# Normalised rows of two fronts and three tails made by ScalarE instead of VectorE, in a Mamba and mixture-of-experts kernel

## The chip, the cores and the metric

One core of a Trainium2 chip runs the kernel. The metric is the device time of one launch in microseconds, smaller is better. A difference of more than about 0.3% can be told from no change.

## What is computed

The input x has 4 sequences (b = 0 to 3) of 512 rows of 128 numbers, in fp32. The reference, cut to what matters here:

```python
def _layernorm(x, g, b): return (x - mean(x)) * rsqrt(var(x) + eps) * g + b
# block 1, on the layer-normed x (so two norms follow each other)
h = _layernorm(_layernorm0(x), ln_gamma, ln_beta)
xin, z = split(h @ in_proj_w.T)
xc  = silu(causal_conv4(xin) + conv_b)
dt, B, C = split(xc @ x_proj_w.T);  dt = softplus(dt @ dt_proj_w.T + dt_proj_b)
state[s] = exp(dt * A[s]) * state[s] + dt * xc * B[s]          # 16 states, a scan over 512 rows
y = (sum_s state[s] * C[s] + xc * D) * silu(z)
x = x + _layernorm0(x) + y @ out_proj_w.T
# block 2, on the layer-normed x: one expert of 8 for each row
e = argmax(xn @ centroids.T);  alpha = sigmoid(max affinity)
x = x + xn + alpha * (relu(xhat_e @ w1[e].T + b1[e]) @ w2[e].T + b2[e])
```

A layer norm needs (x - mean) * r for each row, with the row's mean and r as two numbers of a partition. The change is about who makes these products.

## The kernel before, in words

Rows lie on the 128 partitions, four blocks (TB = 4) of 128 for a sequence. Inner channels lie on partitions too (NC = 2 halves of 128). The body is 64 **steps** n = 16 b + s, one for each sequence b and state s. In a step ScalarE makes dA (`decay`, L1005, two activations of 128x512), VectorE makes dBu into PSUM (`inject`, L1269, two products of 128x512) and scans both halves (`scan`, L1282), GpSimd multiplies with C (`read_out`, L1545, two products called hC) and TensorE adds the result up into psY (`sum_state`, L695). In the odd steps from the fourth of a sequence on, sequence 0 left out (19, 21 and so on; `by_token`), the dBu of the step comes from TensorE instead: ScalarE weighs dtuT (`weigh`, L1030, four activations of 128x256) and TensorE transposes (`turn_dBu`, L688); VectorE injects only in the even steps. TensorE also spreads B over the partitions ahead of each inject (`spread_B`, L659).

All other work is on an **agenda**, a list of items for each step, written by hand in the tables FRONT, TAIL and TAIL_LAST as an offset from the start of the sequence's steps. Each engine walks through the same agenda in order and issues its share of each item; semaphores order the engines among each other. ScalarE issues in step n first `decay(n + 2)`, then `weigh(n + 2)` where that is due, then its items of step n. TensorE issues the spread or the transposes for step n + 1, the sum of step n - 2, then its items. VectorE puts its items between the inject and the scan of the next step that has an inject (in the by-token part, the items of two steps together); below that place is called the slot before a scan. GpSimd issues `read_out(n)` and then its items, among them `front_add` (L1535, offset 12) and `front_dtu` (L1521, offset 13), each one product of 128x1024.

The **front** of a sequence prepares it, during the steps of the sequence before. Its first items are `front_moments` (VectorE, bn_stats, bn_aggr and two small products, L1175 to L1181), `front_root` (ScalarE, log and exp of eight numbers), `front_norm` (VectorE: four linked products of the Newton step `newton`, L1186 to L1189, then xh = (x - mean) * r as four tensor_scalar of 128x128, L1202, and two small products for the residual, L1204 and L1206), and `front_turn` (TensorE transposes xh, L595; ScalarE copies it to hT, L929). The fronts of sequences 2 and 3 have all of these on the agenda; those of 0 and 1 make xh ahead of the steps. `front_res` (ScalarE, L919) makes the residual of the same shape, four activations with scale and bias of a row.

The **tail** of a sequence ends it, during the steps of the next: yz is transposed and projected, `tail_moments`, `tail_root` and `tail_norm` do the second norm, with xe made by four tensor_scalar (L1325) as in front_norm. Then `tail_xeT` (TensorE transposes xe, L744; ScalarE copies it, L1043), `tail_aff` (TensorE's products with the centroids, L751), `tail_choose` (VectorE, L1332 to L1347: the argmax), `tail_rank` (TensorE) and `tail_place` (VectorE) give each row its slot; `route` follows, and the rows are scattered to DRAM and read back as tiles of one expert. Tails 0, 1 and 2 start at steps 19, 35 and 51. From step 49 on the agenda has expert tiles too: `tile_turn`, `tile_up` and `tile_down` on TensorE and ScalarE (L792, L801, L819; L1054, L1063, L1076), and the 37 tiles go on after step 63, when there are no scans. Tail 3 is after the last step and has its own table.

Items of one table entry follow each other in a step in the order of the tables. What ScalarE, for one, does for `tail_xeT(b)` therefore stands behind `decay(n + 2)` and `weigh(n + 2)` of the step it is filed under.

The functions:

## Time and profile before

| | us |
|---|---|
| runs shown | 404.74, 403.35, 404.47 |
| median | 404.47 |
| profiled execution, whole time | 402.74 |
| span of the profiled execution, first to last instruction | 401.0 |
| VectorE busy in it | 309.3 |
| ScalarE busy | 261.6 |
| TensorE busy with matmuls | 302.1 |
| GpSimd busy | 247.0 |

A row of a timeline gives the start in us from the start of the span, the time of the group in us, engine, line of the kernel, operation, output and inputs by the program's names, shapes, how many instructions are merged, and in brackets how long the engine sat idle before it and what ended the idle time. DVE is VectorE, ACT ScalarE, PE TensorE's matmuls, POOL GpSimd. Durations of successive instructions overlap a little, so the cost of a group in line is read from its start to the start of what follows.

### The profile page before, as it was taken

To read this page: it belongs to the slowest core of one execution; us is meant where nothing else is said; L and a number is where in the kernel's file an instruction comes from. 1 tells how busy PE (TensorE), PEld (TensorE's weight loads), DVE (VectorE), ACT (ScalarE), POOL (GpSimd) and SP (SyncE) were. 2 spreads that over 40 slices of the span, in tenths; PEclk is the share of its full clock that TensorE was granted. 3 is DMA by queue.
4 is the path that set the end of the run, shared out by engine and by line. 5 is a ranking of instruction groups with operands and counts; after the bars stand their busy time and mean duration, and the time that the engine had idled before them with its cause. 6 is when DMAs were issued, how large, how long until landed. Compare 5 with 4: busy or idle time off the path is not lost.

```text
span 401.0 us, 6658 instructions
## 1 busy us (share of the span) xinstructions
PE 302.1 (75%) x1890; PEld 241.9 (60%) x1890; DVE 309.3 (77%) x635; ACT 261.6 (65%) x551; POOL 247.0 (62%) x228
## 2 busy tenths in 40 slices
PE   7954885845599687457987725579999899888991
PEld 5512454535476565345666424368889799877991
DVE  7459999786988999999689998855698996561321
ACT  4478376497657948845597765519998756554670
POOL 6036676838575466766644849996166667667642
PEclk9985997687989958886996868669999999998997
DMA  6939422211322112121212221185233353345310
GB/s 182 335 125 239 106 79 63 74 35 43 78 78 81 29 56 81 27 78 53 63 53 47 59 63 40 53 253 191 81 108 131 129 162 112 104 139 165 136 64 3
DMA packets 34864, 40.07 MB, mean 100 GB/s; under 512 B 3957, under 2 KB 20203, under 8 KB 34828
## 3 DMA queue, kind: packets, MB, share of 16 engines
q1 hardware_dynamic: 31851, 36.89, 30.8%
q0 software_dynamic: 1904, 2.35, 2.0%
q10 hardware_dynamic: 1072, 0.40, 0.4%
q8 instruction: 17, 0.28, 0.3%
q14 instruction: 20, 0.16, 0.1%
HBM read 25.03 MB, written 6.14 MB: 78 GB/s over the span
## 4 chain that ended last, share of the span: by engine, by line
PE 42%; DVE 24%; issue 13%; ACT 12%; DMA 3%; POOL 3%; SPq 0%; DVEq 0%; ACTq 0%; POOLq 0%
DVE hs_room L1282 10%; PE psY L695 7%; DVE psX L1269 6%; PE psU L801 5%; PE psF L819 4%; PE psY L819 4%; ACT dA L1005 3%; PE psB L801 3%; PE psF L610 2%; ACT dBuT L1030 2%; POOL hC_room L1545 2%; PE psU L610 2%; PE psB L659 1%; PE psF L583 1%; DMA w1s<-w_raw 1%
## 5 line engine op out<-in xcount | busy, mean ns | idle before, releaser
L1545 POOL TENSOR_TENSOR hC_room<-hs_room,Cb 128x512 f32<-128x512 f32 x127 | 158.2, 1270 | 89.5 <-DVE hs_room L1282 88.5
L1282 DVE TENSOR_TENSOR_SCAN hs_room<-dA,psX 128x512 f32<-128x512 f32 x108 | 126.3, 1201 | 2.3 <-PE psX L688 1.7
L695 PE MATMUL psY<-ident,hC_room 128*128 128x128 f32 x512 | 80.0, 309 | 8.6 <-POOL hC_room L1545 8.6
L695 PEld LDWEIGHTS psY<-ident,hC_room 128*128 128x128 f32 x512 | 70.2, 161 | 14.7 <-POOL hC_room L1545 10.4
L1005 ACT ACTIVATE dA<-room,Aneg 128x512 f32<-128x512 f32 x64 | 42.5, 713 | 20.9 <-DVE hs_room L1282 19.4
L1005 ACT ACTIVATE dA<-dt,Aneg 128x512 f32<-128x512 f32 x64 | 42.6, 719 | 9.0 <-DVE hs_room L1282 7.9
L659 PE MATMUL psB<-parts,pick 96*128 96x512 bf16 x44 | 19.3, 440 | 28.9 <-DVE psX L1269 21.7
L1269 DVE TENSOR_TENSOR psX<-room,psB 128x512 f32<-128x512 f32 x50 | 31.8, 679 | 8.7 <-PE psB L659 8.7
L1063 ACT ACTIVATE hh<-psU,w1s 128x128 f32<-128x128 f32 x104 | 29.6, 370 | 12.0 <-PE psU L801 11.9
L1030 ACT ACTIVATE dBuT<-dtuT,BT 128x256 f32<-128x256 f32 x80 | 33.9, 496 | 0.5 <-PE psX L688 0.5
L1571 POOL DMA_INDIRECT out_dram<-room,token x26 | 26.5, 1020 | 11.4 <-issue 6.4
L1269 DVE TENSOR_TENSOR psX<-dtu,psB 128x512 f32<-128x512 f32 x38 | 24.3, 683 | 11.0 <-PE psB L659 10.9
L1054 ACT ACTIVATE xsT<-psF,w1s 128x128 f32<-128x128 f32 x37 | 17.0, 460 | 22.0 <-PE psF L792 11.1
L801 PE MATMUL psU<-xsT,w1s 128*128 128x128 f32 x208 | 27.7, 276 | 1.6 <-ACT xsT L1054 1.6
L801 PEld LDWEIGHTS psU<-xsT,w1s 128*128 128x128 f32 x208 | 25.5, 192 | 2.4 <-ACT xsT L1054 2.2
L659 PEld LDWEIGHTS psB<-parts,pick 96*128 96x128 bf16 x44 | 4.7, 107 | 36.8 <-issue 33.3
L688 PE MATMUL psB<-ident,dBuT 128*128 128x128 f32 x80 | 14.9, 317 | 14.5 <-ACT dBuT L1030 11.1
L819 PE MATMUL psF<-w_raw,hh 128*128 x176 | 25.5, 288 | 0.0
L688 PEld LDWEIGHTS psB<-ident,dBuT 128*128 128x128 f32 x80 | 10.9, 163 | 22.2 <-ACT dBuT L1030 16.9
L1282 DVE TENSOR_TENSOR_SCAN hs_room<-dA,psB 128x512 f32<-128x512 f32 x20 | 23.9, 1194 | 0.3 <-issue 0.3
L1557 POOL DMA_INDIRECT x_tiles<-xe,slot x16 | 15.8, 988 | 12.3 <-issue 5.8
L688 PE MATMUL psX<-ident,dBuT 128*128 128x128 f32 x80 | 13.9, 301 | 12.4 <-DVE hs_room L1282 12.3
(261 smaller groups left out, 585.1 us busy)
## 6 DMA issues: line engine op xcount, KB each, us to landing
Cb<-c_rows SPq DMA_DIRECT2D x64, 256.0 KB, 3.3
w1s<-w_raw SPq DMA_DIRECT2D x37, 259.0 KB, 2.4
w_raw<-in_L_ffn_w_dram SPq DMA_DIRECT2D x16, 256.0 KB, 6.0
x_tiles<-xe SPq DMA_DIRECT2D x7, 264.0 KB, 6.7
room<-x_tiles SPq DMA_DIRECT2D x5, 264.0 KB, 3.5
xt<-in_L_attn_x_dram SPq DMA_DIRECT2D x3, 256.0 KB, 3.9
x_tiles<-xe SPq DMA_DIRECT2D x3, 198.0 KB, 6.9
hs_room<-x_tiles SPq DMA_DIRECT2D x2, 264.0 KB, 3.6
```

The source lines that it names most:

```text
L659: pe.matmul(psB[:, :], pick[:, s:s + 1].broadcast_to([3 * BC, P]), parts[b % 2][:, :], start=True, stop=True).then_inc(S["Bb_mm"], 1)
L688: t = pe.transpose(dBu_bank(n, c)[:, j * P:(j + 1) * P], dBuT[:, j, c, :], ident[:, :])
L695: t = pe.matmul(psY[:, j, c * P:(c + 1) * P], src[:, c, j * P:(j + 1) * P], ident[:, :], start=first and j % 2 == 0 and c == 0, stop=True, ...
L801: t = pe.matmul(up_bank(m)[:, j * P:(j + 1) * P], w1s[m % STAGES][:, j * P:(j + 1) * P], xsT[m % 2][:, :], start=(j == 0), stop=(j == NF - ...
L819: t = pe.matmul(down_rows(m), hh[m % 2][:, j, :], w2T[:, bass.ds(expert[m], 1), j, :], start=False, stop=(j == NF - 1))
L1005: act.activation(dA[n % AHEAD][:, c, :], dt[b % 2][:, c, :], ACT.Exp, scale=Aneg[:, c, s:s + 1])\
L1030: t = act.activation(dBuT[:, j, :, :], dtuT[:, :, j, :], ACT.Copy, scale=BT[b % 2][:, j, s:s + 1])
L1063: act.activation(hh[m % 2][:, j, :], up_bank(m)[:, j * P:(j + 1) * P], ACT.Relu, bias=w1s[m % STAGES][:, F + j:F + j + 1]).then_inc(S["rel ...
L1269: dve.tensor_tensor(dBu_bank(n, c)[:, :], dtu[b % 2][:, c, :], psB[:, :], ALU.mult).then_inc(S["dBu_ok"], 1)
L1282: dve.tensor_tensor_scan(hs[n % AHEAD][:, c, :], dA[n % AHEAD][:, c, :], dBu_bank(n, c)[:, :], 0.0, ALU.mult, ALU.add).then_inc(S["h_ok"], 1)
L1545: pool.tensor_tensor(hC[n % AHEAD][:, c, :], hs[n % AHEAD][:, c, :], Cb[n // PAIR % RING][:, n % PAIR, :], ALU.mult).then_inc(S["hC_ok"], 1)
L1571: pool.indirect_dma_start(out=out_rows, out_offset=bass.IndirectOffsetOnAxis(ap=token[g][:, i:i + 1], axis=0), in_=ys[g][:, i, :], in_offs ...
```

## The change

VectorE no longer makes xh in fronts 2 and 3, nor xe in tails 0, 1 and 2. It makes the product -mean * r of each row (bx, bxe; one instruction of 128x4) and ScalarE computes r * x + (-mean * r) with Identity, scale and bias from a row's numbers, four activations of 128x128. For this the agenda gets two items: `front_xh` at offset -2 and `tail_xe` at offset 5, where `tail_xeT` was. `front_moments`, `front_root` and `front_norm` go from offsets -3, -2, -1 to -5, -4, -3, and `tail_xeT` from 5 to 6, into the step of `tail_aff` and `tail_choose`. Fronts 0 and 1 and tail 3 stay as they are.

```diff
@@ -126,6 +126,8 @@
         yy = sb("yy", [P, 2, TB])
         sc1 = sb("sc1", [P, TB])
         sc2 = sb("sc2", [P, TB])
+        bx = sb("bx", [P, TB])
+        bxe = sb("bxe", [P, TB])
         xh = sb("xh", [P, TB, DM])
         xres = [sb(f"xres{i}", [P, TB, DM]) for i in range(2)]
         hT = sb("hT", [P, PADL + L])
...
@@ -271,7 +273,7 @@
 
             return (psF[0], psF[0]) if b < B - 1 else (psX[0], psX[1])
 
-        FRONT = (("front_moments", -3), ("front_root", -2), ("front_norm", -1), ("front_turn", 0), ("front_conv0", 1),
+        FRONT = (("front_moments", -5), ("front_root", -4), ("front_norm", -3), ("front_xh", -2), ("front_turn", 0), ("front_conv0", 1),
                  ("front_conv1", 2), ("front_conv2", 3), ("front_conv3", 4), ("front_silu", 5), ("front_z", 5),
                  ("front_xproj", 6), ("front_uD", 6), ("front_low", 7), ("front_dt", 9),
                  ("front_parts", 8), ("front_abs", 9), ("front_exp", 10), ("front_rounding", 11), ("front_res", 11),
@@ -279,7 +281,7 @@
                  ("turn_dtu", 15))
 
         TAIL = (("tail_turn0", 0), ("tail_turn1", 1), ("tail_proj", 2), ("tail_moments", 2), ("tail_root", 3),
-                ("tail_norm", 4), ("tail_xeT", 5), ("tail_aff", 6), ("tail_choose", 6),
+                ("tail_norm", 4), ("tail_xe", 5), ("tail_xeT", 6), ("tail_aff", 6), ("tail_choose", 6),
                 ("tail_gate", 7), ("tail_rank", 7), ("tail_sigm", 8), ("tail_place", 8))
         TAIL_LAST = (("tail_turn0", 0), ("tail_turn1", 0), ("tail_proj", 1), ("tail_moments", 1), ("tail_root", 2),
                      ("tail_norm", 2), ("tail_xeT", 4), ("tail_aff", 5), ("tail_choose", 5), ("tail_gate", 5),
@@ -910,6 +912,22 @@
             def tail_root(b):
                 root(vv2, lny[1], yy2, S["vv2_ok"], S["y2_ok"], b)
 
+            def front_xh(b):
+
+                act.wait_ge(S["bx_ok"], b - 1)
+                act.wait_ge(S["hT_mm"], b)
+                for j in range(TB):
+                    act.activation(xh[:, j, :], xt[b % 2][:, j, :], ACT.Identity,
+                                   bias=bx[:, j:j + 1], scale=rs[:, 1, j:j + 1]).then_inc(S["xh_ok"], 1)
+
+            def tail_xe(b):
+
+                act.wait_ge(S["bxe_ok"], b + 1)
+                for j in range(TB):
+                    t = act.activation(xe[b][:, j, 0:DM], x1[:, j, :], ACT.Identity,
+                                       bias=bxe[:, j:j + 1], scale=rs2[:, 1, j:j + 1])
+                t.then_inc(S["xe_ok"], 1)
+
             def front_res(b):
 
                 act.wait_ge(S["stat_ok"], b + 1)
@@ -1077,8 +1095,8 @@
                                scale=row[:, GATE:GATE + 1], bias=row[:, SHIFT:SHIFT + 1]).then_inc(S["ys_ok"], 1)
 
             have = dict(turn_B=turn_B, turn_dtu=turn_dtu, tail_turn0=lambda b: tail_yzT(b, 0), tail_turn1=lambda b: tail_yzT(b, 1),
-                        tail_root=tail_root, tail_xeT=tail_xeT,
-                        tail_gate=tail_gate,
+                        tail_root=tail_root, tail_xe=tail_xe, tail_xeT=tail_xeT,
+                        tail_gate=tail_gate, front_xh=front_xh,
                         tile_turn=tile_turn, tile_up=tile_up, tile_down=tile_down,
                         turn_expert=expert_weights,
                         front_root=front_root, front_res=front_res, front_turn=front_hT,
@@ -1198,9 +1216,13 @@
                 if b:
                     dve.wait_ge(S["xres_ok"], b)
                     dve.wait_ge(S["hT_mm"], b)
-                for j in range(TB):
-                    dve.tensor_scalar(xh[:, j, :], xt[b % 2][:, j, :], mv[:, j, 0:1], rs[:, 1, j:j + 1],
-                                      ALU.subtract, ALU.mult).then_inc(S["xh_ok"], 1)
+                if b > 1:
+                    dve.scalar_tensor_tensor(out=bx[:, :], in0=mv[:, :, 0], scalar=-1.0, in1=rs[:, 1, :],
+                                             op0=ALU.mult, op1=ALU.mult).then_inc(S["bx_ok"], 1)
+                else:
+                    for j in range(TB):
+                        dve.tensor_scalar(xh[:, j, :], xt[b % 2][:, j, :], mv[:, j, 0:1], rs[:, 1, j:j + 1],
+                                          ALU.subtract, ALU.mult).then_inc(S["xh_ok"], 1)
                 dve.scalar_tensor_tensor(out=sc2[:, :], in0=mv[:, :, 0], scalar=-1.0, in1=rs[:, 0, :],
                                          op0=ALU.mult, op1=ALU.mult)
                 dve.tensor_scalar(sc1[:, :], rs[:, 0, :], 1.0, None, ALU.add).then_inc(S["stat_ok"], 1)
@@ -1319,7 +1341,13 @@
                 link(dve.tensor_tensor(nr[:, 1, :], rs2[:, 0, :], nr[:, 0, :], ALU.mult))
                 if b == 0:
                     dve.wait_ge(S["tiles_zero"], 16 * sum(len(c) for c in CHUNKS))
+                if b < B - 1:
+                    dve.scalar_tensor_tensor(out=bxe[:, :], in0=mv2[:, :, 0], scalar=-1.0, in1=rs2[:, 1, :],
+                                             op0=ALU.mult, op1=ALU.mult)
                 dve.tensor_tensor(xe[b][:, :, SCALE], nr[:, 1, :], nr[:, 0, :], ALU.add)
+                if b < B - 1:
+                    dve.tensor_copy(xe[b][:, :, SHIFT], mv2[:, :, 0]).then_inc(S["bxe_ok"], 1)
+                    return
                 dve.tensor_copy(xe[b][:, :, SHIFT], mv2[:, :, 0])
                 for j in range(TB):
                     t = dve.tensor_scalar(xe[b][:, j, 0:DM], x1[:, j, :], mv2[:, j, 0:1], rs2[:, 1, j:j + 1],
```

## Rows read from the trace of the kernel before

**Rows 1.** busy time of the engines over the span, from the page

```profile
PE 302.1 (75%) x1890; PEld 241.9 (60%) x1890; DVE 309.3 (77%) x635; ACT 261.6 (65%) x551; POOL 247.0 (62%) x228
```

**Rows 2.** timeline of ScalarE: start, us, engine, line, operation, tiles, count, idle before

```profile
85.20 1.63 ACT L919 ACTIVATE xres<-xt,sc 128x128 f32<-128x128 f32 x4
```

**Rows 3.** timeline of VectorE around front 2, same columns

```profile
94.03 1.29 DVE L1269 TENSOR_TENSOR psX<-room,psB 128x512 f32<-128x512 f32 x2 [3.46 <-PE psB L659]
95.23 0.86 DVE L1175 BATCH_NORM_STATS2 bst<-xt 128x6 f32<-128x128 f32 x4
...
96.86 2.33 DVE L1282 TENSOR_TENSOR_SCAN hs_room<-dA,psX 128x512 f32<-128x512 f32 x2
...
103.70 0.49 DVE L1186 TENSOR_TENSOR rs<-yy 128x8 f32<-128x8 f32 x1
...
104.83 1.11 DVE L1202 TENSOR_SCALAR xh<-xt,mv,rs 128x128 f32<-128x128 f32 x4
105.86 0.15 DVE L1204 SCALAR_TENSOR_TENSOR sc<-mv,rs 128x4 f32<-128x4 f32 x1
```

**Rows 4.** timeline of TensorE around front 2

```profile
92.48 1.09 PE L583 MATMUL psF<-ident,w_raw 128*128 128x128 f32 x4 [6.27 <-ACT w_raw L895]
```

**Rows 5.** timeline of GpSimd around front 2

```profile
94.12 2.36 POOL L1521 TENSOR_TENSOR dtu<-dt,room 128x1024 f32<-128x1024 f32 x1
```

**Rows 6.** timeline of VectorE around front 3

```profile
161.36 2.32 DVE L1282 TENSOR_TENSOR_SCAN hs_room<-dA,psX 128x512 f32<-128x512 f32 x2
...
167.00 0.86 DVE L1175 BATCH_NORM_STATS2 bst<-xt 128x6 f32<-128x128 f32 x4
...
168.31 0.49 DVE L1180 TENSOR_SCALAR vv<-mv 128x4 f32<-128x4 f32 x1
168.84 1.18 DVE L1181 SCALAR_TENSOR_TENSOR vv<-vv,mv 128x4 f32<-128x4 f32 x1
...
175.59 0.45 DVE L1186 TENSOR_TENSOR rs<-yy 128x8 f32<-128x8 f32 x1
176.07 1.20 DVE L1187 TENSOR_TENSOR rs<-rs,vv 128x8 f32<-128x8 f32 x1
```

**Rows 7.** timeline of GpSimd around front 3

```profile
165.20 2.35 POOL L1535 TENSOR_TENSOR room<-room 128x1024 f32<-128x1024 f32 x1
167.51 2.49 POOL L1545 TENSOR_TENSOR hC_room<-hs_room,Cb 128x512 f32<-128x512 f32 x2
169.97 2.35 POOL L1521 TENSOR_TENSOR room<-room 128x1024 f32<-128x1024 f32 x1
```

**Rows 8.** timeline of ScalarE in tail 0

```profile
144.16 1.33 ACT L1005 ACTIVATE dA<-dt,Aneg 128x512 f32<-128x512 f32 x2 [1.72 <-DVE hs_room L1282]
145.41 1.69 ACT L1030 ACTIVATE dBuT<-dtuT,BT 128x256 f32<-128x256 f32 x4
```

**Rows 9.** timeline of TensorE, affinities of tails 0 and 1

```profile
146.12 1.72 PE L751 MATMUL psF<-vec,yzT 128*128 128x8 f32 x8
...
219.59 0.95 PE L751 MATMUL psF<-vec,yzT 128*128 128x8 f32 x8
```

**Rows 10.** timeline of VectorE, start of choose in tail 0

```profile
147.87 0.19 DVE L1332 TENSOR_TENSOR aff<-psF,nr 128x32 f32<-128x32 f32 x1 [0.21 <-PE psF L751]
```

**Rows 11.** timeline of ScalarE in tail 2

```profile
297.64 0.60 ACT L1043 ACTIVATE yzT<-psF 128x512 f32<-128x512 f32 x1
...
299.70 1.70 ACT L1030 ACTIVATE dBuT<-dtuT,BT 128x256 f32<-128x256 f32 x4
301.30 1.12 ACT L1063 ACTIVATE hh<-psU,w1s 128x128 f32<-128x128 f32 x4
302.29 0.47 ACT L1054 ACTIVATE xsT<-psF,w1s 128x128 f32<-128x128 f32 x1
```

**Rows 12.** timeline of TensorE, affinities of tail 2

```profile
302.08 0.96 PE L751 MATMUL psF<-vec,yzT 128*128 128x8 f32 x8
```

**Rows 13.** timeline of VectorE, start of choose in tail 2

```profile
303.08 0.19 DVE L1332 TENSOR_TENSOR aff<-psF,nr 128x32 f32<-128x32 f32 x1 [1.37 <-PE psF L751]
```

More of the change, by code:

```diff
@@ L232, in build @@
                 hot16_ok rank_mm slot_ok te_ok xsT_mm xsT_ok up_mm relu_ok down_mm ys_ok gate_ok
-                stat_ok xh_ok xres_ok hT_mm hT_ok conv_mm u_ok uD_ok z_mm zs_ok xp_mm low_ok rest_ok parts_ok
+                stat_ok bx_ok bxe_ok xh_ok xres_ok hT_mm hT_ok conv_mm u_ok uD_ok z_mm zs_ok xp_mm low_ok rest_ok parts_ok
                 dt_mm av_ok rv_ok zz_ok ww_ok lw_ok nc_ok dt_ok dtu_ok
```

## Prediction

> **What bounds the kernel now.** I read the page's busy table first. VectorE is busy 309.3 of 401.0 us, ScalarE 261.6 [rows 1]: VectorE is the fullest but no engine is full over the whole span, so the stretches of the five changed places decide. I went through VectorE's timeline, then ScalarE's, TensorE's and GpSimd's of the same stretches. What to see: between 94 and 245 us VectorE has hardly an idle line. Each step is two products into PSUM (inject, L1269, or a TensorE transpose in their place), two scans (L1282), and between them the vector items of the agenda, in line. An instruction taken out there starts the next scan earlier, unless TensorE or ScalarE is late. After 265 us, with the expert tiles running, VectorE waits for TensorE and ScalarE several times.
>
> Two facts decide the rest. First, small instructions of VectorE are held while GpSimd works. At 168.31 a product of four numbers took 0.49 us and at 168.84 one took 1.18, where 0.15 is what such a product takes undisturbed (105.86) [rows 3]; they end at 168.8 and 170.0 [rows 6], where GpSimd's two products that began at 167.51 (1.25 us each) end [rows 7]. At 176.07 L1187 took 1.20 in the same way [rows 6]. Each time one linked VectorE instruction gets through between two of GpSimd's, because its successor comes 0.2 us later, when GpSimd has already started again. Scans, injects and bn_stats were not stretched. Second, a tail's affinities hang on a relay: xe, TensorE's transpose, ScalarE's copy (tail_xeT, 0.60 us), TensorE's products (L751), VectorE's choose (L1332).
>
> **What is removed and added on VectorE.** Four instructions in each of five places: 104.83 to 105.86, 1.03 us from the first of xh to the next instruction [rows 3]. Added: one product of 128x4, some 0.08 us (105.86, the same instruction, is followed by the next after 0.08) [rows 3]. Net 0.95 us a place, 4.75 in all, if nothing else moved. On ScalarE four activations with scale and bias from a tile are added: 1.63 us for four, 85.20 [rows 2], 8.2 us in all.
>
> **Front 2 (step numbers of the agenda).** Moments go from step 13 to 11, so from before scan 14 to before scan 12. They cost 1.63 us (95.23 to 96.86) [rows 3]. After scan 13 VectorE waits 3.46 us for TensorE's spread of B (94.03) [rows 3], and that waits for ScalarE's copies of expert weights, 6.27 us at 92.48 [rows 4], behind the res, table loads and log of front 1. None of these waits for the moments, so 1.63 us are hidden: -1.63. The norm goes to before scan 14, at 95.23. There GpSimd will be in front_dtu: it ran from 94.12 to 96.48 [rows 5], and scan 12, 1.63 us later, puts GpSimd back by that less some slack, I estimate 1.0: 95.15 to 97.5. The second linked instruction of the norm is then held to 97.5, about 2.2 us; the 0.32 of hold at 103.70 goes [rows 3]. Sum: -1.63 - 0.95 + 2.2 - 0.32 = -0.7; by start times (scan 14 from 96.86 to 98.4, scan 16 from 106.01 to 105.2) -0.8. I take -0.8. No row shows a 2.35 us instruction of GpSimd holding one of VectorE; bounds: not held at all -2.9, held and the moments not hidden +0.8. The four activations at step 14 find ScalarE ahead of the scans, and TensorE turns xh only at step 16: nothing. The root, two activations on eight numbers, moves behind expert copy 11: nothing.
>
> **Tail 0.** The norm ends 0.95 earlier. ScalarE makes xe between 140.4 and 142.0 and then waits for scan 24 (it idled 1.72 us until 144.16) [rows 8], so xe itself is covered. But tail_xeT moves from step 24 to step 25. ScalarE's order in a step is decay, weigh, agenda, so xeT now stands behind decay 27 and weigh 27: decay starts at 143.2 (scan 24 ends 0.95 earlier) and takes 1.25 us to the start of weigh, which takes 1.65: 146.1 [rows 8]. TensorE's transposes, now behind spread 26, end at 146.2. xeT ends at 146.9, and the affinities take 1.72 us [rows 9]: 148.7. VectorE started choose at 147.87 [rows 10]; it would be ready at 146.6 and now waits 2.1 us. Queued behind the affinities on TensorE are front_dt, the transposes of step 27 and the rank, so scan 27 is late as well. Term: +0.8. Bounds: -0.95 (wait hidden by GpSimd's hold of choose), +0.9.
>
> **Front 3.** Moments before scan 28 instead of 30, norm before scan 30 instead of 32. Here nothing is idle to hide them: moving costs 0, and xh gives 0.95. The holds change. Count from the start of scan 28. It was 161.36; the slot before scan 30 opened at 167.00, 5.65 later, and scan 30 started at 169.95, 8.6 later (the 1.18 us from 168.84) [rows 6]. GpSimd runs front_add until 167.5, two products of hC 29 and front_dtu (2.35) back to back [rows 7]: boundaries at 6.15, 7.4, 8.65 and 11.0 us. The slot now holds the norm with four linked instructions: they are let through at 6.15, 7.4, 8.65 and 11.0. Scan 30 starts at 11.45. The norm's hold is 4.75 us in place of 1.34 + 1.31 = 2.65 (what 168.31, 168.84, 175.59 and 176.07 took above some 0.17 each) [rows 6]. Sum: +4.75 - 2.65 - 0.95 = +1.15, I take +1.2. Bounds: -3.6 with no hold at all, +1.5. ScalarE's xh (step 30) has ended before decay 33 can start.
>
> **Tail 1.** The same order, with a faster TensorE: the eight products of the affinities took 0.95 us where tail 0 had 1.72 [rows 9]. So the term is 0.8 less, and I take 0. Bounds -0.95 and +1.6 (the affinities, and front_dt behind them, slow as in tail 0).
>
> **Tail 2, among expert tiles.** ScalarE is packed. In before xeT ran at 297.64 [rows 11]. Now xe takes its place, to 299.25, and tile_down follows to 299.6; then decay 59 to 300.8, weigh (1.6 from start to start) to 302.4, the four relus of a tile (1.0) to 303.4, tile_turn to 303.75 and xeT to 304.35. The rows from 299.70 to 302.29 are this queue as it was, without xe ahead and xeT behind [rows 11]. TensorE's affinities (0.96, before at 302.08) [rows 12] end at 305.35, and VectorE's choose starts at 305.4 instead of 303.08 [rows 13]. Behind the waiting affinities TensorE has the transposes of scan 59 and tile_up 8, and ScalarE waits for tile_up, so all three engines move: +2.3. Later VectorE runs without idle to the route, and TensorE waits for it: nothing gives it back. Bounds +1.3 (ScalarE alone late) and +2.9.
>
> **Sum.** -0.8 + 0.8 + 1.2 + 0 + 2.3 = +3.5 us. The profiled execution took 402.74 us (span 401.0 and 1.7 around it), 1.7 below the median of the runs; against itself 406.2, and against the median of 404.47: 408.0.
>
> **Rivals.** (1) GpSimd's hold is shorter than I reckon: its 2.35 us instructions do not hold VectorE to their end, or the norm's small instructions slip in. For it: no row with such a hold. Against: three of 1.2 us, each to the end of GpSimd's instruction. Front 2 is then -2.9 and front 3 -0.95: -2.9 + 0.8 - 0.95 + 0 + 2.3 = -0.75, 403.7 us. Beside it stands a rule. The Trainium skill (Advanced Engine Details and Errata, Mode Summary) says that GpSimd and VectorE's two-port instructions block each other; read narrowly, only the tensor_scalar of the norm (L1188) would be held. By that front 3 would give some 3.5 us less and the whole sum 0.0. The trace disagrees with the narrow reading: L1187, with two tensors, took 1.20 us [rows 6].
>
> (2) The other side, faster: the tails' relay is covered. TensorE takes the transposes early, ScalarE has the copy done before VectorE gets to choose, and each tail gives its 0.95. It decides where ScalarE's decay and weigh end more than 1.6 us (copy and affinities) before VectorE is through inject. For it: ScalarE idles 1.72 us ahead of decay 27 [rows 8], so it is not full there. Against: it idles for the very scan that releases the decay, and weigh and the copy can only follow it. -0.8 + 1.2 - 2.85 = -2.45, 402.0 us. The Trainium skill (Perfetto Trace Analysis, Optimizing Scalar/DVE Operations) speaks for this side: with VectorE saturated, moving work to ScalarE may pay. (3) Both, -2.9 - 0.95 - 2.85 = -6.7, 397.8 us. (4) All upper bounds together, above all a slow TensorE in tails 0 and 1 and front 2's moments not hidden: +0.8 + 0.9 + 1.5 + 1.6 + 2.9 = +7.7, 412.2 us. (5) That the change does not do what it says can be left out: the instructions are plainly there.
>
> **How the numbers follow.** Forecast 0.55, (1) 0.17, (2) 0.13, (3) 0.07, (4) 0.08. Predicted: 408.0. The range reaches from (2) to short of (4): 402.0 to 411.0; (3) and the end of (4) stay out. A measurement tells 0.3%, 1.2 us, from no change: faster is (2), (3) and a little of (1), 0.21; same is most of (1) and the edge of the forecast, 0.20; slower 0.59. The forecast's own range is 405.7 to 411.0.
>
> **What would show it.** VectorE's wait for L751 at L1332: 2.1, 2 and 4.7 us in the three tails instead of 0.2, 0 and 1.4. L1189 or its neighbours at 2 us and more in fronts 2 and 3. The wait of 3.46 us ahead of inject 14 at about 1.8. If L1186 to L1189 stay under 1.3 us, rival 1; if no wait at L1332 grows, rival 2. The forecast is wrong in size if TensorE's pace in the tails changes, since the affinities took 1.72 us in one and 0.95 in another.

## The result

The changed kernel took 405.31 us (median of 20 runs) where the kernel before took 403.93 (20 runs in the same comparison). The ratio is 1.0073, with an interval from 1.0042 to 1.0104, that is 1.7 to 4.2 us slower. The forecast was 408.0 in a range of 402.0 to 411.0, on a base of 404.47; its step of +3.5 us compares with the +2.9 of the ratio and the +1.4 of the medians. Ratios are taken over undisturbed executions of both kernels and medians over all of them, so the two can differ by some tenths of a per cent.

The profiled execution was the longest of the changed kernel's 20 (410.29 us, span 408.6). A second profile, from a later repeat (e9 below), took 402.59 us with a span of 400.9. I read both: what only one of them shows is not put down to the change unless another kernel with the same edit shows it too.

The busy line of the page, to be read beside [rows 1]:

```profile
PE 306.6 (75%) x1890; PEld 246.0 (60%) x1890; DVE 306.7 (75%) x620; ACT 269.3 (66%) x571; POOL 247.1 (60%) x228
```

VectorE is 2.6 us less busy and ScalarE 7.7 us more. The four instructions left VectorE in five places, but longer ones elsewhere took back nearly half of the 4.75 us. The linked products of the norms grew most.

**The hold in fronts 2 and 3.** Timeline of VectorE of the changed kernel, around front 2 and front 3 (start, duration, engine and line, output and inputs, in brackets the idle time before it and what ended it):

```profile
96.86 1.29 DVE L1291 TENSOR_TENSOR psX<-room,psB 128x512 f32<-128x512 f32 x2 [1.82 <-PE psB L661]
98.06 2.23 DVE L1204 TENSOR_TENSOR rs<-yy 128x8 f32<-128x8 f32 x1
100.33 0.17 DVE L1205 TENSOR_TENSOR rs<-rs,vv 128x8 f32<-128x8 f32 x1
...
170.06 0.46 DVE L1204 TENSOR_TENSOR rs<-yy 128x8 f32<-128x8 f32 x1
170.56 1.20 DVE L1205 TENSOR_TENSOR rs<-rs,vv 128x8 f32<-128x8 f32 x1
171.79 1.20 DVE L1206 TENSOR_SCALAR rs<-rs 128x8 f32<-128x8 f32 x1
173.02 2.26 DVE L1207 TENSOR_TENSOR rs<-rs,yy 128x8 f32<-128x8 f32 x1
```

Timeline of GpSimd of the changed kernel in the same two places:

```profile
97.89 2.37 POOL L1549 TENSOR_TENSOR dtu<-dt,room 128x1024 f32<-128x1024 f32 x1
...
170.46 2.50 POOL L1573 TENSOR_TENSOR hC_room<-hs_room,Cb 128x512 f32<-128x512 f32 x2
172.92 2.33 POOL L1549 TENSOR_TENSOR room<-room 128x1024 f32<-128x1024 f32 x1
```

The product of eight numbers at 98.06 ends at 100.29, and GpSimd's dtu at 100.26. The one at 173.02 ends at 175.28, and GpSimd's at 175.25. In front 3 the four linked instructions took 0.46, 1.20, 1.20 and 2.26 us. Each of the last three starts just after GpSimd has begun an instruction and ends just after GpSimd's ends. The wait ahead of inject 14 is 1.82 us instead of 3.46 [rows 3].

**The relay in tail 2.** Timeline of ScalarE of the changed kernel:

```profile
300.46 1.64 ACT L927 ACTIVATE xe<-win_raw,bxe,rs 128x128 f32<-128x128 f32 x4
302.00 0.44 ACT L1094 ACTIVATE room<-psF,room 128x128 f32<-128x128 f32 x1
302.34 1.32 ACT L1023 ACTIVATE dA<-dt,Aneg 128x512 f32<-128x512 f32 x2
303.57 1.69 ACT L1048 ACTIVATE dBuT<-dtuT,BT 128x256 f32<-128x256 f32 x4
305.17 1.11 ACT L1081 ACTIVATE hh<-psU,w1s 128x128 f32<-128x128 f32 x4
306.16 0.46 ACT L1072 ACTIVATE xsT<-psF,w1s 128x128 f32<-128x128 f32 x1
306.50 0.59 ACT L1061 ACTIVATE yzT<-psF 128x512 f32<-128x512 f32 x1
```

Timeline of TensorE of the changed kernel, and below it VectorE's start of choose:

```profile
304.06 0.62 PE L746 MATMUL psF<-ident,xe 128*128 128x128 f32 x4
307.15 1.88 PE L753 MATMUL psF<-vec,yzT 128*128 128x8 f32 x8 [2.47 <-ACT yzT L1061]
308.88 1.09 PE L690 MATMUL psB<-ident,dBuT 128*128 128x128 f32 x4
309.77 1.92 PE L697 MATMUL psY<-ident,hC_room 128*128 128x128 f32 x8
...
309.06 0.19 DVE L1360 TENSOR_TENSOR aff<-psF,nr 128x32 f32<-128x32 f32 x1 [5.42 <-PE psF L753]
```

ScalarE's order is the one that the forecast wrote down: xe, tile_down, decay 59, weigh 59, four relus, tile_turn, and only then the copy (L1061). In before the copy came first [rows 11]. The copy starts 6.0 us after xe did. TensorE stands idle for 2.47 us, and when it starts again its products take nearly twice as long: 1.88 us for the affinities that took 0.96 [rows 12]. VectorE waits 5.42 us in place of 1.37 [rows 13]. In tails 0 and 1 it waits 1.19 us each at the same place (1.20 in e9).

**A ledger of stages.** I took the start of each scan from VectorE's timeline in every kernel's profile and subtracted the start of the same scan in before. The table gives by how much this difference grows in each stretch, in us (minus is a gain; the row on tail 1 includes front_dt and scan 43). Its fifth column, tail 2 alone, leaves the fronts and tails 0 and 1 as they are in before, so what stands there up to scan 55 is what one execution differs from another. The last two rows go by spans given to a tenth of a us.

| stretch of scans | change | change again (e9) | fronts (e1) | xh only, not moved (e12) | tail 2 alone (e3) | tails 0, 1 alone (e2) |
|---|---|---|---|---|---|---|
| start-up to 0 | +2.88 | +0.07 | +0.84 | +1.74 | +0.89 | +0.02 |
| 0 to 11 | +0.02 | 0.00 | +0.18 | +0.21 | -1.41 | -1.41 |
| 11 to 16, front 2 | -0.92 | -0.72 | -0.92 | -1.01 | +0.13 | +0.23 |
| 16 to 22 | -0.70 | -0.71 | -0.71 | -0.36 | -0.08 | -0.18 |
| 22 to 27, tail 0 | +0.02 | +0.03 | +0.24 | +0.23 | +0.01 | -0.06 |
| 27 to 32, front 3 | +0.99 | +0.99 | +1.08 | -0.94 | +1.14 | +1.69 |
| 32 to 36 | -1.52 | -1.51 | -1.52 | -1.16 | -0.69 | -0.98 |
| 36 to 44, tail 1 | -0.17 | -0.15 | +0.02 | +0.02 | +0.03 | +1.86 |
| 44 to 55, first tiles | +2.30 | +0.15 | -0.04 | -0.19 | +0.44 | +0.01 |
| 55 to 60, tail 2 | +4.52 | +3.04 | -0.01 | -0.05 | +2.28 | -0.06 |
| 60 to the end | +0.18 | -1.29 | -0.16 | -1.39 | -0.04 | +0.08 |
| whole span | +7.6 | -0.1 | -1.0 | -2.9 | +2.7 | +1.2 |

The long profile lost 2.88 us before scan 0 and 2.37 at scan 52 (the first expert tile's xsT waited 11.93 us for a DMA of w1s until 271.14). Neither is there in the repeat, so neither is put down to the change. Between the two profiles of the changed kernel the stretches from scan 11 to 44 agree within 0.2 us. The +1.14 and +1.69 of e3 and e2 at front 3, where they change nothing, lie whole between scans 27 and 28 (front_dt, behind a slower TensorE: its granted clock, the share of its full 2.4 GHz, was 0.50 and 0.53 from 140 to 157 us; 0.5 is the level of 1.2 GHz); from 28 to 32 both are at 0.0, the changed kernel at -0.65 and e12 at -0.94.

### The profile page after: what moved, and what is told of

Its sections match the earlier page's. It is cut to its first block, busy times and chain, and to the rows that moved or that the text cites. A ratio compares the mean times of both kernels' runs of the same rounds, so it can differ in the third digit from the quotient of the medians.

```text
span 408.6 us, 6665 instructions
## 1 busy us (share of the span) xinstructions
PE 306.6 (75%) x1890; PEld 246.0 (60%) x1890; DVE 306.7 (75%) x620; ACT 269.3 (66%) x571; POOL 247.1 (60%) x228
## 4 chain that ended last, share of the span: by engine, by line
PE 42%; DVE 21%; ACT 15%; issue 13%; POOL 5%; DMA 2%; SPq 0%; DVEq 0%; ACTq 0%; POOLq 0%
DVE hs_room L1304 9%; PE psY L697 6%; PE psU L803 5%; DVE psX L1291 5%; ACT dA L1023 5%; PE psF L821 5%; PE psY L821 4%; ACT dBuT L1048 3%; PE psB L803 3%; POOL hC_room L1573 2%; PE psU L612 2%; DMA w1s<-w_raw 2%; PE psY L536 1%; PE psX L612 1%; PE psB L690 1%
## 5 line engine op out<-in xcount | busy, mean ns | idle before, releaser
L697 PE MATMUL psY<-ident,hC_room 128*128 128x128 f32 x512 | 81.8, 314 | 6.3 <-POOL hC_room L1573 6.3
L697 PEld LDWEIGHTS psY<-ident,hC_room 128*128 128x128 f32 x512 | 72.3, 165 | 12.6 <-POOL hC_room L1573 8.0
L803 PE MATMUL psU<-xsT,w1s 128*128 128x128 f32 x208 | 29.9, 291 | 3.4 <-ACT xsT L1072 3.4
L803 PEld LDWEIGHTS psU<-xsT,w1s 128*128 128x128 f32 x208 | 28.1, 208 | 3.9 <-ACT xsT L1072 3.6
L690 PE MATMUL psX<-ident,dBuT 128*128 128x128 f32 x80 | 15.4, 326 | 15.7 <-DVE hs_room L1304 15.4
L821 PEld LDWEIGHTS psF<-w_raw,hh 128*128 128x128 f32 x176 | 21.4, 192 | 1.5
```

The lines of the kernel that those rows point to most:

```text
L690: t = pe.transpose(dBu_bank(n, c)[:, j * P:(j + 1) * P], dBuT[:, j, c, :], ident[:, :])
L697: t = pe.matmul(psY[:, j, c * P:(c + 1) * P], src[:, c, j * P:(j + 1) * P], ident[:, :], start=first and j % 2 == 0 and c == 0, stop=True, ...
L803: t = pe.matmul(up_bank(m)[:, j * P:(j + 1) * P], w1s[m % STAGES][:, j * P:(j + 1) * P], xsT[m % 2][:, :], start=(j == 0), stop=(j == NF - ...
L821: t = pe.matmul(down_rows(m), hh[m % 2][:, j, :], w2T[:, bass.ds(expert[m], 1), j, :], start=False, stop=(j == NF - 1))
```

## The experiments

All are edits of the changed kernel. The places are written as three sets: XH has the fronts whose xh ScalarE makes, XE the tails whose xe it makes, MOVED the fronts whose moments, root and norm stand two steps earlier. A tail that is not in XE has tail_xeT in step 5, as in before. The change itself is XH = (2, 3), XE = (0, 1, 2), MOVED = (2, 3). Of each edit the line that sets a run apart is shown, and the rest is left out. First four that take the change apart.

**e1, the fronts alone.** VectorE makes xe in all tails; xh of fronts 2 and 3 stays on ScalarE, with the moved steps.

```diff
+        XH, XE, MOVED = (2, 3), (), (2, 3)
```

> Only fronts 2 and 3 are changed (ScalarE makes xh, the moments, the root and the norm two steps earlier); all tails as before. By the terms of the prediction (-0.8 and +1.2) the time is +0.4 us against the kernel before. By the stage differences of the two traces (scan 12 to 16 -0.9, scan 16 to 22 -0.7, scan 27 to 32 +1.0, scan 35 to 36 -1.5) it is about -2 us. Rival, that the whole loss of the changed kernel sits in the fronts' holds: +2 us or more. The four Newton products of front 3 should take some 0.5, 1.2, 1.2 and 2.3 us here too.

Measured: 401.13 us (before 403.77), ratio 0.9947 [0.9914, 0.9980]. In this comparison the fronts are a gain of about 2 us, where I had +0.4 (e11 below repeats it with less). The ledger confirms the two sums, -0.92 at front 2 and +1.08 at front 3, and shows what they missed: 0.71 more by scan 22 and 1.52 by scan 36. Of the 1.52, e2 and e3 have 0.98 and 0.70 with their fronts as before, so only 0.5 to 0.8 of it can be the fronts'.

**e2, tails 0 and 1 alone.** Fronts and tail 2 as in before.

```diff
+        XH, XE, MOVED = (), (0, 1), ()
```

> Only tails 0 and 1 are changed (ScalarE makes xe, the transpose of xe one step later); fronts and tail 2 as before. Terms of the prediction: +0.8 and 0, so +0.8 us. Rival (the relay is covered by other work): -1.9 us. VectorE's wait for the affinities in tails 0 and 1 should be 1 to 2 us each instead of 0.2 and 0.

Measured: 403.93 us (before 403.77), ratio 1.0021 [0.9979, 1.0064]. That decides nothing between +0.8 and 0. The profile says more. Timeline of VectorE of e2 in tail 0:

```profile
147.54 0.19 DVE L1370 TENSOR_TENSOR aff<-psF,nr 128x32 f32<-128x32 f32 x1 [2.12 <-PE psF L763]
...
148.22 1.15 DVE L1378 TENSOR_TENSOR score<-score,firstw 128x32 f32<-128x32 f32 x1
...
155.34 1.22 DVE L1314 TENSOR_TENSOR_SCAN hs_room<-dA,psX 128x512 f32<-128x512 f32 x1 [1.76 <-PE psX L700]
```

Timeline of TensorE in the same tail, first of e2, then of the changed kernel, in fences of their own:

```profile
145.63 1.87 PE L763 MATMUL psF<-vec,yzT 128*128 128x8 f32 x8 [0.69 <-ACT yzT L1071]
```

```profile
148.24 1.06 PE L753 MATMUL psF<-vec,yzT 128*128 128x8 f32 x8 [1.43 <-ACT yzT L1061]
```

With affinities of 1.87 us the wait at choose is 2.12 us, the 2.1 that I forecast with 1.72. In the changed kernel they took 1.06 us and the wait was 1.19. From 140 to 157 us the granted clock was 0.53 in e2, 0.60 in before and 0.80 in the changed kernel.

But the longer wait didn't make the next scan later. From the start of scan 24 to that of scan 26 both kernels take 10.38 us, where before takes 9.70. Timeline of VectorE and below it GpSimd of the changed kernel in choose, then GpSimd of e2:

```profile
149.78 1.21 DVE L1366 TENSOR_TENSOR score<-aff,mx 128x32 f32<-128x32 f32 x1
151.02 1.19 DVE L1368 TENSOR_TENSOR score<-score,firstw 128x32 f32<-128x32 f32 x1
...
149.68 2.49 POOL L1573 TENSOR_TENSOR hC_room<-hs_room,Cb 128x512 f32<-128x512 f32 x2
```

```profile
146.84 2.48 POOL L1583 TENSOR_TENSOR hC_room<-hs_room,Cb 128x512 f32<-128x512 f32 x2
```

In the changed kernel choose starts early enough to have two instructions held by GpSimd's two products, to 152.2. In e2 it starts 1 us later after scan 24 and has one held (1.15 us at 148.22), to 149.4. Both are through just behind the same products of GpSimd, 9.8 us after the start of scan 24. Against before the time from scan 24 to scan 26 grows by 0.68 us, less than the 0.89 us that scan 24 gained: tail 0 is -0.21 by scan 26 in e2, and about the same in the changed kernel against e1.

What e2 loses comes behind that, in TensorE's queue: the second half of scan 27 waits 1.76 us, and scan 28 starts 1.68 later against scan 27. e3, with tail 0 as in before and a clock of 0.50, loses 1.14 there, so some 0.5 us can be the edit's. In tail 1 the pattern is the same (affinities 1.87 us, wait 2.12), and there e2 loses 1.86 us, nearly all at scan 44, with a clock of 0.50 from 217 to 230 us; the changed kernel, with 0.83, loses nothing. So in tails 0 and 1 the relay costs about what it saves, and more where TensorE is slow.

**e3, tail 2 alone.** Fronts and tails 0 and 1 as in before.

```diff
+        XH, XE, MOVED = (), (2,), ()
```

> Only tail 2 is changed. Prediction: +2.3 us, from ScalarE's queue (xe 1.6 us, then decay, weigh, the relus of a tile and its turn ahead of the copy of xeT). If TensorE's wait of 2.5 us for that copy also costs it its clock, as in the trace of the changed kernel, where the affinities took 1.88 us instead of 0.96 and tile_up 1.92 instead of 1.06: +4.5 us. Rival, that tail 2 costs nothing and the loss is elsewhere: 0, or -0.9.

Measured: 405.78 us (before 403.77), ratio 1.0074 [1.0033, 1.0115]: tail 2 alone costs as much as the first comparison gave for the whole change. Timeline of TensorE of e3, then VectorE's choose:

```profile
304.72 1.06 PE L763 MATMUL psF<-vec,yzT 128*128 128x8 f32 x8 [2.45 <-ACT yzT L1071]
...
306.98 1.06 PE L813 MATMUL psU<-xsT,w1s 128*128 128x128 f32 x8
...
305.81 0.19 DVE L1370 TENSOR_TENSOR aff<-psF,nr 128x32 f32<-128x32 f32 x1 [4.59 <-PE psF L763]
```

Here TensorE waits as long (2.45 us) but keeps its pace: tile_up's eight products take 1.06 us, not the 1.92 of the changed kernel. The wait at choose is 4.59 us, forecast 4.7, and the stage costs 2.28, forecast 2.3. That shows the relay's cost with TensorE at full speed (granted clock 1.00).

**e4, dtu one step later.** The changed kernel with GpSimd's front_dtu behind step 14, out of the norm's way.

```diff
-                 ("front_log", 11), ("front_add", 12), ("front_dtu", 13), ("turn_B", 14),
+                 ("front_log", 11), ("front_add", 12), ("front_dtu", 14), ("turn_B", 14),
```

> The changed kernel with GpSimd's front_dtu one step later (offset 14 instead of 13), so that in the slots before scans 14 and 30 GpSimd has no 2.35 us product to do. If GpSimd's instruction holds VectorE's small ones to its end, the first Newton product of front 2 falls from 2.2 to some 0.2 us and the fourth of front 3 from 2.3 to 0.2, and the time is some 4 us under that of the changed kernel, about -1 us against the kernel before. If the long instructions had another cause, they stay, and the time is that of the changed kernel, +2.9 us.

Measured: 404.30 us (before 403.77), ratio 1.0098 [1.0045, 1.0150]. Timeline of VectorE of e4, the first and the fourth linked instruction of the two norms, and inject 32:

```profile
96.43 0.16 DVE L1214 TENSOR_TENSOR rs<-yy 128x8 f32<-128x8 f32 x1
...
169.95 0.17 DVE L1217 TENSOR_TENSOR rs<-rs,yy 128x8 f32<-128x8 f32 x1
...
176.65 1.29 DVE L1301 TENSOR_TENSOR psX<-room,psB 128x512 f32<-128x512 f32 x2 [1.73 <-POOL room L1559]
```

Both holds of 2.2 us are gone once no GpSimd instruction of 2.3 us runs there: 2.23 became 0.16, 2.26 became 0.17. That shows the cause of the two long holds. The stage of front 2 goes from -0.92 to -2.27, that of front 3 only from +0.99 to +0.71, because the dtu is now late for those who need it: inject 32 waits 1.73 us for it, and inject 48 waits 8.20 us for GpSimd, where before's waits 3.29 for TensorE. The time as a whole is no better than the change's, where I had expected some 4 us less. Tail 2 cost 4.66 us here.

Then four on what a better arrangement would be, and repeats.

**e5 and e10, the copy kept with xe.** The whole change, but tail_xeT in the same step as tail_xe.

```diff
+        XH, XE, MOVED = (2, 3), (0, 1, 2), (2, 3)
...
+                ("tail_norm", 4), ("tail_xe", 5), ("tail_xeT", 5), ("tail_aff", 6), ("tail_choose", 6),
```

> The changed kernel with tail_xeT back in the step of tail_xe (offset 5), so that ScalarE's copy no longer stands behind the decay and the weighing of the next step. In tails 0 and 1 the wait for the affinities should go back to about 0 and each tail give its 0.95 us. In tail 2 TensorE now waits some 2 us for xe ahead of its transposes and turns scan 57 late, but does not wait for the copy: a cost of some 1.7 us instead of 2.3 to 4.5. Sum against before: fronts -2.1, tails 0 and 1 -1.9, tail 2 +1.7, so -2.3 us. Rival, that the tails lose by ScalarE's load and not by the order: as the changed kernel, +2.9.

Measured: 400.61 us (before 403.35), ratio 0.9944 [0.9901, 0.9986]. The stages of this profile: tail 0 -0.64, tail 1 +1.13, tail 2 +1.43. VectorE's wait at choose fell to 0, 0.2 and 1.7 us. What is late in tail 2 now is a scan. Timeline of TensorE of e5, then VectorE's second half of scan 57:

```profile
296.07 0.66 PE L756 MATMUL psF<-ident,xe 128*128 128x128 f32 x4 [2.09 <-ACT xe L937]
296.57 0.60 PE L700 MATMUL psX<-ident,dBuT 128*128 128x128 f32 x4
...
297.21 1.22 DVE L1314 TENSOR_TENSOR_SCAN hs_room<-dA,psX 128x512 f32<-128x512 f32 x1 [1.90 <-PE psX L700]
```

TensorE now waits for xe itself, with the transposes of the running scan queued behind it. It was measured once more beside the change:

> The change with the copy xeT in the same step as xe, once more beside the two others. Theory (with the copy ahead of decay 27, 43 and 59 the tails' gain is kept in part, the fronts' whole): 2 to 2.5 us under before, ratio 0.994, and 4 to 5 us under the change as it is. Rival (the first comparison was a lucky chip): within 0.3% of before.

Measured: 403.37 us (before 403.43), ratio 0.9919 [0.9871, 0.9967]. Its times fall into two groups, four from 397.6 to 398.6 and eight from 402.6 to 408.7 (in e5 too: seven from 397.1 to 400.7, five from 403.6 to 406.5). The ratio rests on the shorter ones; by the medians it is no faster than before here (403.43), nor than the changed kernel beside it (402.53). So it is not shown to be faster. The profiled one was 404.82, with 1.92 us lost before scan 11 at a wait for TensorE's spread of B that is 3.23 us long instead of 1.32, a place that the edit doesn't touch, and with tail 2 at +3.03. Tail 1 gave 0.88 there, where e5 lost 1.13; the granted clock from 217 to 230 us was 0.85 and 0.60.

**e6 and e12, xh on ScalarE with nothing moved.** Moments, root and norm where before has them, xh in the step behind the norm; VectorE makes xe.

```diff
-        FRONT = (("front_moments", -5), ("front_root", -4), ("front_norm", -3), ("front_xh", -2), ("front_turn", 0), ("front_conv0", 1),
+        FRONT = (("front_moments", -5), ("front_root", -4), ("front_norm", -3), ("front_xh", 0), ("front_turn", 0), ("front_conv0", 1),
...
+        XH, XE, MOVED = (2, 3), (), ()
```

> Fronts 2 and 3 only, with moments, root and norm at their old offsets (-3, -2, -1) and ScalarE's xh at offset 0, ahead of the transposes of the same step. Nothing is hidden in the 3.5 us idle of VectorE, and no Newton product meets front_dtu. Each front gives 0.95 us: -1.9 us against before, if ScalarE's xh does not make the transposes of xh late. If the gain of the fronts alone came from the earlier moments and not from xh, this kernel is at 0.

> Only xh of fronts 2 and 3 on ScalarE, root and norm where before has them and xh at the step of the norm, once more. Theory (ScalarE is idle there and TensorE turns xh a step later anyway, so each front gives its net 0.95 us and nothing else moves): 1.9 us under before, scan 16 and scan 32 each 0.95 earlier against the scans before them. Rival (its first profile's 0.95 each are real but drown, TensorE or a transfer taking them back after scan 36): within 0.3% of before.

Measured: 400.78 us (before 403.35), ratio 0.9990 [0.9937, 1.0043], and again 399.96 us (before 402.53), ratio 0.9973 [0.9937, 1.0009]. Over all executions the means are 400.27 us (24 runs) and 403.07 (51 runs of before), 2.8 us (0.7%) apart. But both intervals of the ratio include 1 and their middles are 0.1 and 0.3% under it, so a gain is likely and not shown. Its highest times are 402.27 and 403.24, before's 409.24 and 406.27. Timeline of VectorE of e12 in front 2:

```profile
105.59 0.49 DVE L1214 TENSOR_TENSOR rs<-yy 128x8 f32<-128x8 f32 x1
106.12 0.17 DVE L1215 TENSOR_TENSOR rs<-rs,vv 128x8 f32<-128x8 f32 x1
...
106.72 0.16 DVE L1230 SCALAR_TENSOR_TENSOR bx<-mv,rs 128x4 f32<-128x4 f32 x1
...
106.95 2.32 DVE L1314 TENSOR_TENSOR_SCAN hs_room<-dA,psX 128x512 f32<-128x512 f32 x2
```

The holds are those of before (0.49 at L1214, as in [rows 3]), bx takes the place of xh, and scan 16 starts 1.36 us after the start of the norm, where it was 2.31. Stage 27 to 32 gives 0.94, the net 0.95 that I had worked out.

**e7, the steps moved, VectorE keeps xh.** The other half of the fronts' edit.

```diff
+        XH, XE, MOVED = (), (), (2, 3)
```

> Only the moments, the root and the norm of fronts 2 and 3 are two steps earlier; VectorE makes xh and xe as before. Against the kernel with both fronts changed (-2.1 us) the 1.9 us of xh are missing: about -0.2 us against before. Rival, that the earlier moments are the whole gain: -2 us.

Measured: 403.51 us (before 403.35), ratio 1.0032 [0.9982, 1.0082]. Front 2 +0.25, front 3 +2.05. Less xh's 0.95 that is front 3 of e1 (+1.08) and, within 0.3 us, front 2 (-0.92). The move and the offload add up, and in front 3 the move costs 2.0 us, all of it hold: its four linked instructions took 0.57, 1.20, 1.19 and 2.26 us.

**e8, fronts with tails 0 and 1, copy kept with xe.** Tail 2 left to VectorE.

```diff
+        XH, XE, MOVED = (2, 3), (0, 1), (2, 3)
...
+                ("tail_norm", 4), ("tail_xe", 5), ("tail_xeT", 5), ("tail_aff", 6), ("tail_choose", 6),
```

> Fronts 2 and 3 as in the changed kernel, tails 0 and 1 with xe by ScalarE and its transpose and copy in the same step (offset 5), tail 2 as before. Fronts -2.1, tails -0.95 each: -4.0 us against before. If the tails' relay costs something even so, between -2 and -4.

Measured: 401.30 us (before 403.35), ratio 0.9982 [0.9934, 1.0030]. Not the 4.0 us that I expected: tail 0 gave 0.65, but tail 1 cost 1.10, as in e5. In e5's tail 1 TensorE's granted clock was 0.60 from 217 to 230 us (0.79 in before), and scan 43's second half waited 0.86 us for its transposes. e8 has the same wait, with 0.50 from 217 to 230 us.

Last, the change and its fronts once more, side by side.

**e9, the changed kernel again.**

> The changed kernel itself once more, with nothing left out, to see which of its losses belong to it. My theory (the copy xeT behind decay, weigh and four relus in tail 2 costs a fixed 2.3 us, and TensorE's granted clock, fallen during its 2.5 us wait, adds to it): tail 2 costs 2.3 us where the granted clock stays at 1.00 from 298 to 316 us, and 4.5 where it is near 0.81; the 2.4 us that the first profile lost at the first expert tiles (scan 51 to 52) do not come back. Median 1 to 3 us above before on the same chip. Rival (the 4.5 us are the relay alone): tail 2 costs 4.5 at either clock. Rival (the first tiles' loss comes from the change): step 52 costs 2.4 again.

Measured: 402.53 us (before 403.43), ratio 1.0002 [0.9965, 1.0038]. So the loss is not as firm as the first comparison made it look: over both, the median of the changed kernel is 404.69 us (30 runs), that of before 403.62 (49 runs), some 1.1 us apart. From scan 11 to 44 the profile repeats the first one stage by stage. Tail 2 shows TensorE's clock in between. Table by stretch, 298 to 316 us (length, then busy us and count of TensorE, its weight load, VectorE, ScalarE and GpSimd, then the granted clock, DMA share and GB/s), of the changed kernel, of e3, of e9 and of e4, each in its fence:

```profile
298.00:316.00 18.00, 15.41 (x113) 14.14 (x112) 10.59 (x18) 12.50 (x34) 8.69 (x7) 0.81 0.28 91
```

```profile
298.00:316.00 18.00, 15.41 (x137) 14.06 (x136) 12.86 (x31) 15.95 (x43) 8.83 (x8) 1.00 0.30 104
```

```profile
298.00:316.00 18.00, 15.52 (x127) 14.38 (x127) 11.64 (x33) 14.40 (x40) 7.57 (x7) 0.91 0.35 118
```

```profile
298.00:316.00 18.00, 15.54 (x116) 14.66 (x115) 10.10 (x29) 12.77 (x35) 6.14 (x5) 0.81 0.29 101
```

Clock 1.00, 0.91 and 0.81 go with a tail 2 of +2.3 (e3), +3.0 (e9) and +4.5 us (the changed kernel), and e4, which has the same tail 2, repeats the last: 0.81 and +4.7, in an execution of 403.88 us. So the +4.5 doesn't hang on the long execution of 410.29 us. The eight profiles in which VectorE makes xe of tail 2 (before, e1, e2, e6, e7, e8, e11, e12) all have 1.00 in this stretch; of the six in which ScalarE makes it, four have 0.91 or 0.81 (the changed kernel, e4, e9, e10) and two 1.00 (e3, e5). The relay alone costs 2.3 us, and the rest goes with TensorE's pace. That the edit brings the slower pace is likely from this count; how, is not shown.

**e11, the fronts again.**

> Only xh of fronts 2 and 3 on ScalarE with the moved norm, VectorE makes xe, once more beside the change. Theory (the fronts carry the gain, the tails as written the loss): 2 us under before, ratio 0.995, and 4 us under the change as it is. Rival (fronts worth 0.4 us, as I forecast): within 0.3% of before and 3 us under the change.

Measured: 402.75 us (before 403.43), ratio 0.9992 [0.9956, 1.0028]. The direction of e1, a quarter of its size by the medians. Its stages are near those of e1 (-0.60, -0.71, +1.07, -1.51). On this occasion the changed kernel was no slower than its fronts alone, so the 4 us between them that I expected were not there; the two profiles put it at 2.5 from scan 0 to scan 63 (+1.1 and -1.4).

## Why the prediction was right, and where its terms were off

The sign, the main term (tail 2) and both fronts came out by the mechanisms of the forecast. That the time came so near is partly luck: errors of the terms cancel, and a second comparison of the same two kernels gave +0.1 us with an interval from -1.4 to +1.5, which leaves the +3.5 out.

**Front 2, -0.8.** Right, and for the reasons given. The moments hid in the wait for TensorE: 1.82 us left of 3.46. One linked instruction was held for 2.23 us to the end of dtu. Only which one was off: the first was held, since GpSimd started 0.17 us before it, and not the second.

**Front 3, +1.2.** Right: +0.99 in both profiles, with the four durations that the sum had. The rival with a shorter hold is excluded by them and by e4. So is the narrow reading of the Trainium skill (Advanced Engine Details and Errata, Mode Summary): the instructions held longest, 2.23 and 2.26 us, are products of two tensors, not the tensor_scalar.

**Tail 0, +0.8.** Mis-sized. The relay and its wait were right, 2.12 us in e2 with affinities of 1.87 and 1.19 in the changed kernel with 1.06. The step that failed is that this delay reaches the next scan. It doesn't: choose ends behind GpSimd's products either way, with one instruction held instead of two, so e2 with the long wait and the changed kernel with the short one start scan 26 equally late. The stage came to +0.02, and -0.2 against e1. My lower bound of -0.95 named this hold; the forecast left it out. What was right is that the queue behind the affinities makes scan 27 late, but that showed only in e2, where TensorE was slow.

**Tail 1, 0.** Right in number (-0.17 and -0.15) and not for the reason given. I took 0.8 off for a faster TensorE. Scan 40 starts 0.89 us earlier and the way to scan 42 takes 0.67 longer, as at scans 24 and 26 in e2, and the wait was 1.19 us, not 2. A slow TensorE costs here about what the upper bound of +1.6 said: +1.86 in e2.

**Tail 2, +2.3.** Right as a relay, shown alone by e3 (+2.28). Missing was a slower TensorE behind its wait: in the changed kernel's two profiles the stage cost +4.5 and +3.0, in e4 +4.7. My upper bound of +2.9 gave TensorE its old pace.

**What no term had.** The forecast had nothing behind the fronts, and there something was gained. Part of it is TensorE's pace. Timeline of TensorE around scan 17, first of before, then of e9:

```profile
109.66 0.44 PE L659 MATMUL psB<-parts,pick 96*128 96x512 bf16 x1 [3.33 <-DVE psX L1269]
109.89 1.91 PE L695 MATMUL psY<-ident,hC_room 128*128 128x128 f32 x8
111.60 2.71 PE L610 MATMUL psF<-hT,winT 128*128 128x512 f32 x4
```

```profile
107.77 0.60 PE L607 MATMUL psU<-ident,xh 128*128 128x128 f32 x4
109.01 0.38 PE L671 MATMUL psB<-parts,pick 96*128 96x512 bf16 x1 [0.64 <-DVE psX L1301]
109.23 1.04 PE L707 MATMUL psY<-ident,hC_room 128*128 128x128 f32 x8
110.10 1.88 PE L622 MATMUL psF<-hT,winT 128*128 128x512 f32 x4
```

In before TensorE has done all it can and idles 3.33 us until inject 17 ends; then psY's eight products take 1.91 us and the projection 2.71. With the fronts moved it still has xh and an expert's weights to turn, idles 0.64 us, and the same products take 1.04 and 1.88. e1 shows the same 0.64 and 1.04, e3, which leaves the front as it was, the same 3.33 and 1.91. Further on VectorE's wait ahead of inject 20 shrinks from 1.20 to 0.84 us.

That is half of the 0.7 us of the stretch 16 to 22, and it belongs to the move: e7, which moves and leaves xh to VectorE, has it too (wait 0.75, products 1.04, inject 20 at 0.84, scan 20 0.34 us earlier), e12 has not (products 1.80, inject 20 at 1.20). The other 0.37 us come at scan 22 in every kernel in which ScalarE makes xh (e1, e6, e12 and the rest) and not in e7, e2 and e3, where VectorE stands still for 0.31 us ahead of that scan as in before. Why is open. Against e2 and e3 the stretch 16 to 22 is 0.5 to 0.6 us better and 32 to 36 some 0.5 to 0.8.

Together, by the stages of e9: front 2 and behind it -0.7 and -0.6, front 3 and behind it +1.0 and -0.7 (what stands behind them against e2 and e3), tails 0 and 1 -0.2 each (the first against the +0.24 that e1 shows there without them), tail 2 +3.0. That is +1.6 us, and +2.9 with the -0.9 and +4.5 of the first profile. The first comparison measured +2.9, the two together +1.1 by the medians. Equal numbers prove little here, since the first profile is of one execution that took 5 us more than the median and lost 5.3 us elsewhere. So my +3.5 held errors that partly cancel: the fronts 1.4 too dear, tails 0 and 1 together 1.2 too dear, tail 2 between 0.7 and 2.2 too cheap.

**What stays open.** Why an execution loses 2.4 us at scan 52 or gains 1.4 before scan 11 isn't settled. The first is in one profile only, and the second is in e4 and e5 as in e2 and e3, so with the fronts' change and without it. Nor do the runs say why TensorE keeps its pace after 2.45 us of waiting in e3 and loses it in the changed kernel and in e4, or what slows it in tail 1 of e5 and not of e10. And whether e12's arrangement is faster than before at all is left open by its two comparisons.

## What to carry to other kernels

An item that goes to another engine brings its neighbours with it: what the next engine in the relay waits for must stand ahead of that engine's other work in the step, or a saving of 1 us turns into a loss of 2.3. Moving a chain of small instructions earlier has a price of its own, which is what the other engines do in the new slot; here the offload alone was worth more than offload and move together by the stages of the profiles (scans 11 to 36: -2.8 and -3.3 us in e6 and e12, -1.8 and -1.5 in e1 and e11), though the four ratios don't tell them apart (0.9990, 0.9973 and 0.9947, 0.9992). And a gain of under 1% needs a second comparison: two of the same pair of kernels gave 1.0073 and 1.0002.

## What the runs showed that I had not expected

A wait of 2.45 to 2.48 us on TensorE is followed by products at half the pace in some executions and not in others. The affinities behind it took 1.06 us in e3 and e9, 1.77 in e4 and 1.88 in the changed kernel, and tile_up's eight products, some 2 to 4 us later, 1.06 in e3, 1.92 in e9, 1.91 in e4 and 1.92 in the changed kernel; the granted clock of the stretch was 1.00, 0.91, 0.81 and 0.81 (1.00 is the level of 2.4 GHz, and products at half the pace ran at that of 1.2). So with the same wait tail 2 cost 2.3, 3.0 or 4.5 to 4.7 us. In front 2 the effect had the other sign: with work in the wait of 3.33 us, as in e1, e7 and e9, the products behind it kept full pace.

The second was how plainly GpSimd's hold can be turned off: with the 2.3 us instruction moved one step, the same instruction took 0.16 us instead of 2.23 (e4). Four instructions of eight numbers each, 0.7 us of work, filled 5.2 us in front 3 for no other reason.
